# Late weight loads in portions behind rows of maxima, and two other weight loads begun elsewhere

**Trace summary.** How to read it: one execution, slowest core, us unless ns; L and a number is a source line. 1 busy time by engine, 2 the same in 40 slices (tenths; PEclk the granted TensorE clock), 3 DMA queues, 4 the chain that set the end, 5 groups by cost and what they waited for, 6 DMA issues and landing times.

```text
span 843.7 us, 14193 instructions
## 1 busy us (share of the span) xinstructions
PE 703.4 (83%) x5797; PEld 325.8 (39%) x5799; DVE 507.3 (60%) x851; ACT 421.3 (50%) x576; POOL 61.4 (7%) x107
## 2 busy tenths in 40 slices
PE   4568578897878898978778998877799889899997
PEld 1334333333344433334444343334343325354443
DVE  5799823476898425769864165987633754732502
ACT  4117387563445773635557745365775545333200
POOL 3300100001110000110100001110000000000000
PEclk8759889999998999999999999999999999999999
DMA  5501711212131122211311213040122000000000
GB/s 125 160 21 46 240 40 46 78 32 79 54 96 35 40 60 57 63 54 48 96 36 41 77 40 108 12 118 10 42 60 64 21 25 18 0 1 0 13 0 13
DMA packets 32265, 45.77 MB, mean 54 GB/s; under 512 B 6832, under 2 KB 24240, under 8 KB 31946
## 3 DMA queue, kind: packets, MB, share of 16 engines
q1 hardware_dynamic: 27850, 33.43, 14.4%
q0 software_dynamic: 4352, 11.44, 4.6%
HBM read 12.37 MB, written 0.52 MB: 15 GB/s over the span
## 4 chain that ended last, share of the span: by engine, by line
PE 51%; DVE 25%; ACT 14%; issue 6%; DMA 3%; SPq 1%; ACTq 0%; another core or an unknown queue 0%; DVEq 0%
DVE mx L1683 14%; PE wide L1180 10%; ACT prob L1362 8%; PE wide L1290 7%; PE wide L929 4%; PE wide L1021 4%; PE wide L1298 3%; PE wide L1022 3%; PE wide L1120 3%; PE wide L957 2%; PE wide L1029 2%; PE wide L1199 2%; PE wide L972 1%; DMA od<-oa 1%; ACT ra L1326 1%
## 5 line engine op out<-in xcount | busy, mean ns | idle before, releaser
L1683 DVE TENSOR_REDUCE mx<-wide 128x2 f32<-128x768 f32 (+4 forms) x240 | 233.8, 1034 | 50.5 <-PE wide L1089 27.6
L1362 ACT ACTIVATE prob<-wide 128x1024 f32<-128x1024 f32 (+1 forms) x224 | 212.8, 1025 | 42.1 <-PE wide L1133 41.8
L1057 PE MATMUL wide<-kstack,qstack 64*128 64x512 bf16 (+3 forms) x512 | 69.1, 332 | 41.9 <-DVE mx L1683 19.8
L1120 PE MATMUL wide<-qstack,kstack 64*128 64x384 bf16 (+3 forms) x512 | 67.7, 340 | 28.2 <-DVE mx L1683 12.7
L1180 PE MATMUL wide<-prob,va 128*32 128x512 f32 (+3 forms) x1024 | 75.6, 435 | 6.7 <-ACT prob L1362 6.2
L957 PE MATMUL wide<-ident_bf 128*128 128x512 bf16 x301 | 75.2, 385 | 4.4 <-issue 4.4
L1366 ACT ACTIVATE oa<-wide 128x512 f32<-128x512 f32 x64 | 38.0, 598 | 59.7 <-PE wide L1180 59.7
L1334 ACT ACTIVATE mt<-wide 32x512 bf16<-32x512 f32 x32 | 18.6, 580 | 75.8 <-PE wide L1101 75.8
L1290 PE MATMUL wide<-qstack,wv_t 128*128 128x512 f32 x128 | 55.9, 593 | 0.6 <-DVE qstack L1821 0.6
L1690 DVE TENSOR_TENSOR on<-on,od 128x512 f32<-128x512 f32 x16 | 11.1, 691 | 75.0 <-ACT od L1374 70.5
L1180 PEld LDWEIGHTS wide<-prob,va 128*32 128x32 f32 x1024 | 31.7, 109 | 51.1 <-issue 35.8
(11 more groups left out here) (213 smaller groups left out, 995.9 us busy)
## 6 DMA issues: line engine op xcount, KB each, us to landing
qstack<-part SPq DMA_DIRECT2D x96, 128.0 KB, 2.5
kstack<-part POOLq DMA_DIRECT2D x48, 128.0 KB, 3.3
od<-oa SPq DMA_DIRECT2D x16, 256.0 KB, 2.5
on<-oa POOLq DMA_DIRECT2D x16, 256.0 KB, 2.7
w<-in_w SPq DMA_DIRECT2D x4, 832.0 KB, 4.8
wv_t<-in_wv SPq DMA_DIRECT2D x1, 2048.0 KB, 11.6
w<-in_w SPq DMA_DIRECT2D x4, 320.0 KB, 2.9
qstack<-cross_rows SPq DMA_DIRECT2D x10, 128.0 KB, 3.2
```

What stands on the lines that cost most here:

```text
L1057: pe.matmul(slot[:, o:o + keys], QST[b][r, i0 + k, t * P:(t + 1) * P], KST[b][r, i0 + k, 0:keys], start=(k == 0), stop=False, skip_group_c ...
L1120: pe.matmul(slot[:, o:o + L - kt * P], KST[b][r, i, kt * P:(kt + 1) * P], QST[b][r, i, kt * P:L], start=(c == 0), stop=False, skip_group_c ...
L1362: nc.scalar.activation(PR[0:rows, E.buffer(piece, l), :], W.at(piece, l)[0:rows, :], ACT.Exp, scale=SCALE).then_inc(W.free(piece, l), 1)
L1683: v.tensor_reduce(MX[b][:, p, t, :, i:i + n], banks.rearrange("p a (h k) -> p a h k", k=k), AX.X, ALU.max).then_inc(W.free(piece, l), 1)
```

**Old kernel.**

| what | value |
|---|---|
| time, median of 3 runs | 850.02 us (846.04 to 853.38) |
| the profiled execution | 845.82 us, its span 843.7 us |
| busy share | PE 83%, DVE 60%, ACT 50%, POOL 7% |
| chain that ended last | PE 51%, DVE 25%, ACT 14%, issue 6%, DMA 3% |
| DMA moved | 45.77 MB, of it 12.37 MB read from HBM |

**Computes.**

```python
for l in range(N_LAYERS):
    h = rmsnorm(x, n1[l])
    q, k, v = jnp.split(h @ Wqkv[l].T + bqkv[l], 3, axis=-1)
    q, k = apply_rope(split_heads(q, H), cos, sin), apply_rope(split_heads(k, H), cos, sin)
    x = x + merge_heads(sdpa(q, k, split_heads(v, H), causal_bias)) @ Wo[l].T + bo[l]
    qc = split_heads(rmsnorm(x, n2[l]) @ Wq_c[l].T, H)
    kc, vc = jnp.split(memory @ Wkv_c[l].T, 2, axis=-1)
    x = x + merge_heads(sdpa(qc, split_heads(kc, H), split_heads(vc, H), cross_bias)) @ Wo_c[l].T
    h3 = rmsnorm(x, n3[l])
    x = x + jax.nn.silu(h3 @ Wg[l].T) * (h3 @ Wu[l].T) @ Wd[l].T
...
y = gate * char2sub + (1 - gate) * sub2char      # WX; the dense layer before it uses KW
...
gate_raw, value = jnp.split(jnp.einsum('bsd,edh->ebsh', x, w_v), 2, axis=-1)   # WV
y = jnp.einsum('ebsh,ehd->ebsd', gate_raw * jax.nn.sigmoid(gate_raw) * value, w_proj)   # WP
```

**Patch.** The late loads become seven portions of 512 KB (the first has `KW` besides), each issued behind the second portion's row of maxima of a batch's attention in layers 1 to 3. The first `W3` takes the place in layer 0 where the late loads stood. The next `W1` and `BV` are issued behind the first row of maxima that follows their old place in SyncE's order.

```diff
+def next_rows():
+    turn = order("sp")
+    return {next(u for u in turn[turn.index((("w1", 1), l)):] if u[0][0] == "mrow") for l in range(LAYERS)}
+
+W1_BEHIND = next_rows()
...
-        late = [(WX, "wx"), (WP, "wp"), (WV, "wv"), (KW, "kw")]
+        def quarter(tile, name, i):
+            return tile[:, i * 1024:(i + 1) * 1024], d[name][:, i * 1024:(i + 1) * 1024]
+
+        late = [[(KW[:, :], d["kw"]), (WX[:, :], d["wx"])]]
+        late += [[quarter(WP, "wp", i)] for i in range(2)] + [[quarter(WV, "wv", i)] for i in range(4)]
+        spots = [(l, b, n) for l in range(1, LAYERS) for b, n in ((0, 1), (0, 2), (1, 2))]
+        late = dict(zip(spots, late))
...
-        N_LATE = 16 * len(late)
+        N_LATE = 16 * sum(map(len, late.values()))
...
-            sp.dma_start(W3[:, :], d["w3"][0]).then_inc(s_w3, 16)
...
                     sp.dma_start(QST[b][MROW:P:MSTEP, p * PP2:(p + 1) * PP2, :], MT[b][:, p, :])\
                       .then_inc(m_landed[p][b], 16)
+                    if (piece, l) in W1_BEHIND and l < LAYERS - 1:
+                        for k in range(B):
+                            sp.wait_ge(W.free(("vals", k), l), W.read(("vals", k), l))
+                        sp.dma_start(W1[:, :], d["w1"][l + 1]).then_inc(s_w1, 16)
+                        sp.dma_start(BV[:, :], d["bv"][l + 1]).then_inc(s_w1, 16)
+                    if p == PORTIONS - 1:
+                        for tile, src in late.get((l, b, n), ()):
+                            sp.dma_start(tile, src).then_inc(s_late, 16)
...
-                elif s == "w1" and l < LAYERS - 1:
-                    for k in range(B):
-                        sp.wait_ge(W.free(("vals", k), l), W.read(("vals", k), l))
-                    sp.dma_start(W1[:, :], d["w1"][l + 1]).then_inc(s_w1, 16)
-                    sp.dma_start(BV[:, :], d["bv"][l + 1]).then_inc(s_w1, 16)
...
                 elif s == "late" and l == 0:
-                    sp.wait_ge(s_mask, N_MASK)
-                    for tile, name in late:
-                        sp.dma_start(tile[:, :], d[name]).then_inc(s_late, 16)
+                    sp.dma_start(W3[:, :], d["w3"][0]).then_inc(s_w3, 16)
```

**After the run.** New time over old: 0.9914, so faster.

The changed kernel takes 844.47 us in the median of 17 runs (838.85 to 847.94), the kernel before 851.69 us beside it (17 runs, 846.04 to 854.81). The ratio is 0.9914, 95% interval 0.9895 to 0.9932: faster by 0.9%, some 7 us. The ratio on record need not be the quotient of the two medians; where only 4 runs were made it lies up to 0.3% from it. The profiled execution has a span of 837.4 us against 843.7 us.

What follows compares the result with a forecast made beforehand. Late in layer 0 the kernel was taken to be bound by a transfer, `od<-oa`; 8 to 9 us come back, portions (1 us) and W1 about cancel: 850.0 - 8 = 842 us, range 834 to 850.

Steps and rivals of the forecast that it cites:

- the chance of 0.52: Whole kernel: the chance the prediction gave to a time within 1% of the kernel before.
- the 0.42: Whole kernel: the chance the prediction gave to the changed kernel being faster by over 1%.
- Where the gain lies: Late in layer 0: the 3.6 MB of late loads taken away from `od<-oa` give back 8 to 9 us.
- The queue serves in order. So the excess is ...: Layer 0, SyncE's queue: `od<-oa`, issued behind 3.6 MB, waits 12.4 us against a median of 2.5, an excess of 9.9 us.
- The sum: Whole kernel: 850.0 us less 8 us gives the predicted 842 us.
- The transfer held both engines: Late in layer 0: `od<-oa` held ScalarE (9.9 us excess) and TensorE too (5.8 us lost).
- Nearly all on the path: Late in layer 0: of the 8 to 9 us that come back, nearly all shorten the kernel.
- The estimate of 8 to 9 us: Late in layer 0: the time that comes back once `od<-oa` lands in about 4 us instead of 12.4.
- `od<-oa` was expected in about 4 us: Layer 0: with 1 to 2 us of queueing allowed for W3 and the next W1, `od<-oa` lands in about 4 us.
- TensorE's low clock as a further 3 us of loss: Late layer 0: granted clock 0.83, then 0.85, against 0.96 in steady work, costs TensorE some 3 us more.
- The seven portions at 1 us, offset by W1: Layers 1 to 3: portions charged 1 us in all; W1 behind the rows in two layers gives back about as much.
- The feared case: Layers 1 to 3: each portion holds a needed transfer by 3 us, 21 us in all, 863 us; slower by over 1%: 0.06.

**Why the time was right and some of its reasons were not.**

The forecast was 842 us, 8 us less than the 850.0 us of three runs; measured are 844.47 us against 851.69 us, 7.2 us less, ratio 0.9914 (0.9895 to 0.9932). That is within 1%, which had the chance of 0.52, with an interval that just reaches over the line to the 0.42. The main cause: 3.6 MB of late weights moved in layer 0 just when two small transfers were issued that engines wait for, the regrouping of the denominators (`od<-oa`, 256 KB) and a row of maxima (`qstack<-mt`, 32 KB). ScalarE waited 12.4 us for the first, and 2.9 us once the weights were gone; TensorE waited 5.7 us for the second, and then no longer.

- **Where the gain lies: right.** From the issue of that regrouping to the next row of maxima the kernel took 18.91 us before and 11.90 us after, 7.0 us less. With the portions alone, W3 and W1 left in place, that stage took 11.99 us and the kernel 844.79 us (ratio 0.9889); with the change but the loads put back in layer 0, 19.49 us and 852.17 us (ratio 1.0002).
- **"The queue serves in order. So the excess is ...": this step failed as a cause.** It was read from a 32 KB load that took 13.3 us behind the others on SyncE's queue. With the same loads issued from GpSimd's queue, `od<-oa`, with none of them ahead of it on SyncE's, still kept ScalarE waiting for 12.7 us and the kernel took 852.22 us (ratio 0.9998). The delay comes from what the queues share; order on the queue added 2.7 us to the twin transfer `on<-oa` (11.2 us behind the loads, 8.5 us beside them, which the trace of the kernel before already had, 3.0 us without them) and nothing that shows to `od<-oa`. The sum survived because the change takes the bytes away altogether, which ends either kind of delay; a change that only moved them to another queue would have been forecast wrongly by the whole gain. By the Trainium skill ("DMA: Bandwidth & Descriptors", section "Queues, rings and completion order"), the write that reports a transfer's end lands only after every earlier write of the same DMA engine, across its queues. That would hold `od<-oa` on any queue too; no run here tells it from plain sharing of the engines' time.
- **"The transfer held both engines": it did not.** TensorE waited for the row of maxima, until 104.9 us. Had only `od<-oa` been freed, the exponentials could have started some 1.8 us earlier (an estimate, from 107.57 us and the 0.8 us that lie between scores and exponentials), not 7. No run freed one of the two alone. The sum survived this as well, since the late loads held both.
- **"Nearly all on the path": mis-sized.** 9.5 us of the wait went, 7.0 us came through. Behind it stood VectorE's maxima, which held the next exponentials by 2.35 us. Putting 1 MB back lengthened the transfer by 1.5 us and cost the stage nothing (11.89 us); 2 MB lengthened it by 4.8 us and cost 2.3 us. The estimate of 8 to 9 us had taken the wait alone and had not asked what ends last once it is gone.
- **`od<-oa` was expected in about 4 us**, with W3 "some 5 us ahead" of it and W1; it took 2.9 us. W3 was no neighbour at all: it was issued at 75.24 us, 19.6 us ahead, because only the late loads had to wait for the masks. The 1.1 us gained here gave back some of what the hidden wait took, so the two misses partly cancel: that the gain came within 1 us of 8 is in part luck.
- **TensorE's low clock as a further 3 us of loss: not borne out.** From the first scores of batch 1 to the next row of maxima the same 54 matmul records took 5.52 us at a granted clock of 0.59 before and 5.69 us at 0.63 after. The slow work is the same in both kernels and was not given back. The sum rightly did not add it.
- **The seven portions at 1 us, offset by W1: not refuted, and not measured that finely.** ScalarE's waits for `od<-oa` behind this stage come to 19.8 us before and 19.6 us after, and the stage alone accounts for 7.0 of the 7.2 us. The interval of the ratio leaves the whole gain open between 5.8 and 8.9 us, and with all late loads at one place in layer 1 the kernel took 841.35 us, ratio 0.9864 (0.9841 to 0.9887), so a cost of up to 3 us is not excluded. A portion of 512 KB took longer to land than the 3 us assumed, 4.0 to 4.3 us. The feared case, 3 us for each of seven portions and 863 us in all, did not come.

**What to carry to other kernels.**

Issue a bulk load where no small transfer that an engine waits for follows within its time (here about 14 us for 3.6 MB, 240.7 to 254.3 us in the kernel with all of it in layer 1); another queue did not protect the small one here. To size the gain, take the shortened wait and subtract the next wait in line: here 9.5 us less 2.35 us of VectorE's maxima. Here 1 MB fitted under that hidden wait for nothing, so look for the slack before cutting a load in pieces. And ask of each engine which transfer it waits for: two engines idle in one stretch need not wait for the same one.

**What the runs showed of the hardware.**

A 256 KB transfer between SBUF tiles was held about equally, 12.4 and 12.7 us against 2.9 us, by 3.6 MB on its own queue and on another one. Its twin on GpSimd's queue was not: 8.5 us beside the loads and 11.2 us behind them, against 3.0 us.

Runs of one kernel differ along with the granted clock of TensorE: of the changed kernel's 17 the shortest, 838.85 us, has a mean of 0.950 and the longest, 847.94 us, of 0.937. The same work at the start of layer 3, in the changed kernel, and in the kernel with all late loads at one place in layer 1:

```profile
496.00:542.00 46.00, 39.62 (x280) 17.53 (x280) 35.52 (x58) 21.59 (x32) 7.01 (x13) 1.00 0.24 67
```

```profile
495.00:544.00 49.00, 42.90 (x288) 18.94 (x285) 35.87 (x58) 21.79 (x33) 6.99 (x13) 0.93 0.19 53
```

The stretch from one row of maxima to another takes 46 us at a granted clock of 1.00 and 49 us at 0.93. The profile of the second kernel has the longer span (839.8 us against 837.4) though its median is the lower one. Single spans cannot settle a difference of 3 us. Times between two events of a short stage can: from the issue of `od<-oa` to the next row of maxima the four profiles with at most 1 MB in layer 0 read 11.89 to 11.99 us.
